# Reordering loads, means, maxima and the closing products of a fused cross-attention and mixing layer

### Which function is being tuned?

```
def layernorm(x): return (x - mean(x)) / sqrt(var(x) + 1e-5)
def fp8(x): scale = 448 / max|x| over the whole tensor; return float8_e4m3(clip(x*scale)) / scale

# x, ctx: (4, 512, 512) float32
x = x + fp8(layernorm(x)) @ fp8(ctx) + mask            # per batch entry
u = layernorm(x)                                       # transposed: l runs over the 4 entries
u = silu(u_prev * conv_w[:,0] + u * conv_w[:,1])       # two taps along l
q, k, v, g = silu(u@Wq), u@Wk, u@Wv, u@Wg              # 16 heads, then a rotation of q and k
route = argmax(softmax(v . router_w)); weights from it and its running count
o = (q_routed . k_routed, causal over l) @ v           # 4 by 4 for each position and head
out = x + (silu(g) * layernorm_per_head(o)) @ Wout
```

### What was edited?

All of x is loaded ahead of ctx, and the last ctx load is split in two. The mean of chunk 1 now comes from VectorE's moments, and that of chunk 4 from a VectorE reduction of pair sums; GpSimd folds four chunks where it folded five. The maxima of ctx stand later in VectorE's program. The dummy TensorE products that stood between the first transposes and the product of the ctx maximum now stand ahead of both, 36 in place of 16. Twenty dummy products are added around the transposes of the first normalised rows. VectorE convolves before it rotates entry 1, and ScalarE evicts v of entry 1 after the two activations that follow. GpSimd adds the mask to x later. At the end, the fourth g projection stands ahead of the first transposes of z, the first output product is cut in two around the transposes of z for l = 2, the four dummy products go away, the transposes for l = 3 come ahead of the output products of l = 2, and ScalarE squares o of entry 3 ahead of the load of its root table.

```diff
-    MOMENTS, TREES = (0,), (3, 4, 5, 6, 7)
+    MOMENTS, PAIRS, TREES = (0, 1), (4,), (3, 5, 6, 7)
-    LOADS = ("x0", "c0", "x1", "c1", "x2", "x3", "x4", "small", "c2", "c3", "c4")
+    LOADS = ("x0", "x1", "x2", "x3", "x4", "small", "c0", "c1", "c2", "c3", "c4", "c5")
-    CTX_LOADS = ((0,), (1,), (2, 3), (4, 5), (6, 7))
+    CTX_LOADS = ((0,), (1,), (2, 3), (4, 5), (6,), (7,))
...
 # ScalarE
             tap_here(1)
-            take_v(1)
             silu_y(2)
             silu_y(3)
+            take_v(1)
...
             take_g(2)
+            take_g(3)
             take_zT(0)
             take_zT(1)
-            take_g(3)
+            square_o(3, 1)
             nc.scalar.activation(root_warm[:, :], half[:, :], ACT.Sqrt)
-            square_o(3, 1)
...
 # VectorE
+            def pair_sums(c):
+                dve.wait_ge(s_x[c], 16)
+                tiles = slice(c * PARTS, (c + 1) * PARTS)
+                for i in range(PARTS):
+                    ins = nc.vector.tensor_tensor_reduce(x1[:, i, 0:D // 2], X[:, c * PARTS + i, 0:D // 2], X[:, c * PARTS + i, D // 2:],
+                                                         1.0, 0.0, ALU.add, ALU.add, rsum[:, c * PARTS + i:c * PARTS + i + 1])
+                link(ins)
+                nc.vector.tensor_scalar(nmean[:, tiles], rsum[:, tiles], -1.0 / D, None, ALU.mult).then_inc(s_own, 1)
...
             moments(0)
-            ctx_max(0)
+            moments(1)
             x_max(0)
-            ctx_max(1)
             x_max(1)
             end_tree(0)
+            pair_sums(4)
             x_max(2)
             end_tree(1)
             x_max(3)
+            x_max(4)
             end_tree(2)
-            x_max(4)
+            ctx_max(0)
             end_tree(3)
             x_max(5)
-            end_tree(4)
             x_max(6)
-            ctx_max(2)
+            ctx_max(1)
...
-            ctx_max(3)
+            ctx_max(2)
...
+            ctx_max(3)
             ctx_max(4)
             ctx_max(5)
             ctx_max(6)
...
+            convolve(1)
             turn(1)
-            convolve(1)
...
 # GpSimd: the two additions of X to xm move from ahead of rstd to behind centre
...
 # TensorE
+            def keep_on(n):
+                pe.wait_ge(s_x1, 1)
+                for _ in range(n):
+                    nc.tensor.matmul(ps_qk[0][:, 0:P], ident16[:, :], ident16[:, :], start=True, stop=True)
...
             pe.wait_ge(s_mask, 2)
+            keep_warm(36)
             turn_own(0)
-            keep_warm(16)
             pe.wait_ge(s_cmax, 1)
...
+            keep_on(6)
             turn_x1(0)
+            keep_on(14)
             project_qk(0)
...
             project_g(2)
+            project_g(3)
             turn_z(0)
             turn_z(1)
-            project_g(3)
-            project_rows()
+            project_rows((0, 1, 2))
             turn_z(2)
-            fill(4)
+            project_rows((3,))
+            turn_z(3)
             project_halves(2)
-            turn_z(3)
             project_halves(3)
```

More of the change, by code:

```diff
@@ L218, in _ @@
                     act.wait_ge(s_xmax, n - 2)
-                if c in MOMENTS:
-                    act.wait_ge(s_own, MOMENTS.index(c) + 1)
+                if c in MOMENTS + PAIRS:
+                    act.wait_ge(s_own, (MOMENTS + PAIRS).index(c) + 1)
                 elif c in TREES:
@@ L667, in _ @@
                                         ALU.add).then_inc(s_tree, 1)
-            for t in range(OWN):
-                pool.wait_ge(s_mask, t + 1)
-                nc.gpsimd.tensor_tensor(xm[:, t, :], xm[:, t, :], X[:, t, :], ALU.add).then_inc(s_xm, 1)
             pool.wait_ge(s_const, 1)
@@ L684, in _ @@
                                     route_dif[:, :, :].broadcast_to([P, K, BLOCK - P]), ALU.mult).then_inc(s_centred, 1)
+            for t in range(OWN):
+                pool.wait_ge(s_mask, t + 1)
+                nc.gpsimd.tensor_tensor(xm[:, t, :], xm[:, t, :], X[:, t, :], ALU.add).then_inc(s_xm, 1)
             def choices(t):
@@ L821, in project_g @@
                 project(ps_g[l], Wg, l, HALF).then_inc(s_G, 1)
[L823 to L826, removed]
             def turn_z(l):
@@ L838, in turn_z, with project_rows @@
                 ins.then_inc(s_zT, 1)
-            def project_rows():
+            def project_rows(blocks):
                 pe.wait_ge(s_wo, 16)
@@ L844, in project_rows @@
                 pe.wait_ge(s_qe, 4)
-                for b in range(K):
+                for b in blocks:
                     h, j = b // 2, b % 2
@@ L849, in project_rows @@
                                                Wo[:, b, :], start=b == 0, stop=b == K - 1)
-                ins.then_inc(s_E, 1)
+                if blocks[-1] == K - 1:
+                    ins.then_inc(s_E, 1)
             def project_halves(l):
```

### Where does the old version spend its time?

How to read it: one execution, slowest core, us unless ns; L and a number is a source line. 1 busy time by engine, 2 the same in 40 slices (tenths; PEclk the granted TensorE clock), 3 DMA queues, 4 the chain that set the end, 5 groups by cost and what they waited for, 6 DMA issues and landing times. The chain is left out here.

```text
span 96.3 us, 1219 instructions; the slowest of 8 cores (93.5 to 96.3 us)
## 1 busy us (share of the span) xinstructions
PE 53.8 (56%) x400; PEld 32.7 (34%) x400; DVE 64.7 (67%) x129; ACT 48.9 (51%) x119; POOL 21.9 (23%) x37
## 2 busy tenths in 40 slices
PE   0000000059000300999894499995999995998880
PEld 0000000021000200999482255652666663525340
DVE  1063654637779999379997995749797799836110
ACT  6022397928887047659999651146242315371100
POOL 0000007299924670000002000011303870000000
PEclk9999999999999999999999759999999999998888
DMA  2979999999999979980000000040000000000211
GB/s 43 267 94 282 386 398 323 308 272 364 344 350 302 310 258 374 361 323 37 3 7 0 0 0 0 14 95 7 0 0 0 0 0 7 0 0 0 109 54 54
DMA packets 3495, 13.84 MB, mean 144 GB/s; under 512 B 801, under 2 KB 1441, under 8 KB 2209
## 3 DMA queue, kind: packets, MB, share of 16 engines
q1 hardware_dynamic: 3490, 13.77, 44.6%
HBM read 12.98 MB, written 0.52 MB: 140 GB/s over the span
## 5 line engine op out<-in xcount | busy, mean ns | idle before, releaser
L720 PE MATMUL bank<-mask_row,ones 1*64 1x512 f32 x8 | 3.7, 1066 | 20.3 <-DMA mask_row<-in_mask 20.3
L233 ACT ACTIVATE squares<-X,nmean 128x512 f32<-128x512 f32 x16 | 11.3, 714 | 4.5 <-DVE nmean L390 4.2
L378 DVE TENSOR_REDUCE cmax<-craw 128x1 f32<-128x1024 f32 x8 | 9.5, 1212 | 3.7 <-DMA craw<-in_ctx 3.7
L792 PE MATMUL bank<-Wqk,y 128*64 128x256 f32 x64 | 9.2, 438 | 2.7 <-ACT y L277 2.7
L372 DVE TENSOR_REDUCE xmax<-squares 128x2 f32<-128x1024 f32 x8 | 9.7, 1212 | 1.2 <-ACT squares L233 1.2
L665 POOL TENSOR_TENSOR tree<-X 128x512 f32<-128x512 f32 x5 | 6.3, 1263 | 16.5 <-DMA X<-in_x 16.5
L257 ACT ACTIVATE ctx_z<-craw,sc 128x2048 fp8e4<-128x2048 f32 x4 | 7.8, 1998 | 1.4 <-DVEq L451 1.4
L720 PEld LDWEIGHTS bank<-mask_row,ones 1*64 1x64 f32 x8 | 0.8, 212 | 21.5 <-issue 21.5
L792 PE MATMUL bank<-Wv,y 128*64 128x264 f32 x64 | 7.7, 388 | 0.0
L792 PE MATMUL bank<-Wg,y 128*64 128x256 f32 x64 | 7.3, 381 | 0.0
L792 PEld LDWEIGHTS bank<-Wqk,y 128*64 128x64 f32 x64 | 5.0, 158 | 6.2 <-ACT y L277 3.4
(11 more groups left out here) (121 smaller groups left out, 117.1 us busy)
## 6 DMA issues: line engine op xcount, KB each, us to landing
X<-in_x SPq DMA_DIRECT2D x3, 1024.0 KB, 15.4
craw<-in_ctx SPq DMA_DIRECT2D x3, 1024.0 KB, 19.2
X<-in_x SPq DMA_DIRECT2D x2, 512.0 KB, 6.8
craw<-in_ctx SPq DMA_DIRECT2D x2, 512.0 KB, 9.0
Wvt<-in_w_v_turned SPq DMA_DIRECT2D x1, 1024.0 KB, 24.1
Wqk<-in_w_qk SPq DMA_DIRECT2D x1, 1024.0 KB, 20.5
Wg<-in_w_g SPq DMA_DIRECT2D x1, 1024.0 KB, 23.2
Wo<-in_w_o SPq DMA_DIRECT2D x1, 1024.0 KB, 24.5
```

The source lines that it names most:

```text
L233: ins = nc.scalar.activation(squares[:, n % 3, i % PARTS, :], X[:, i, :], ACT.Square, bias=nmean[:, i:i + 1], accum_out=None if c in MOMEN ...
L378: return nc.vector.tensor_reduce(cmax[:, h:h + 1], craw[:, h // 2, h % 2 * width:(h % 2 + 1) * width], AX, ALU.max, apply_absolute_value=True)
L720: ins = nc.tensor.matmul(ps_mask[l // 2][rows(l % 2), :], ones[:, 0:TOK], mask_row[:, l, :], start=True, stop=True)
L792: ins = nc.tensor.matmul(ps[rows(h), 0:width], y[:, l // 2, k, rows(l % 2)], w[:, k, h * width:(h + 1) * width], start=k == 0, stop=k == K ...
```

### How long did it take before?

| what | before |
|---|---|
| median time of 2 runs | 98.49 us (97.9 to 99.08) |
| profiled execution, its own time | 98.15 us |
| span of its slowest core (core 3) | 96.3 us |
| spans of the 8 cores | 93.5 to 96.3 us |
| mean granted TensorE clock of the cores | 0.960 to 1.000 of full speed |
| TensorE busy | 53.8 us |
| VectorE busy | 64.7 us |
| ScalarE busy | 48.9 us |
| GpSimd busy | 21.9 us |

### What was predicted before the run?

Up to 42 us one chain from x to the scale sets the time, with VectorE the limit behind the loads. Gains of 1.95 + 1.1 + 0.6 + 1.5 = 5.1 us, less a little for shifted waits, give 93.6 us, range 91.6 to 96.3.

### Did it help?

The kernel now needs 4.5% less time.

The changed kernel takes 93.70 us (median of 11 runs, 93.17 to 94.67) against 98.04 us for the kernel before (10 runs, 97.27 to 99.08). The ratio is 0.9545, with a 95% interval from 0.951 to 0.958.

The account below looks back on a forecast made before the run.

Parts of the forecast that it names:

- four gains: Whole kernel: 1.95 us in the load stage, 1.1 in the projection clock, 0.6 from convolving first, 1.5 at the end; sum 5.1.
- Load stage: Up to the ctx maximum: VectorE limits behind the loads, so the maximum comes at 38.5 in place of 39.5, 1.0 us gained.
- about 15 us: VectorE's work behind the last tree sum: x maxima, seven ctx maxima at 1.21 us each, small steps and two roundings.
- The added moments and pair sums: Load stage: they add about 2.8 us to VectorE's work.
- The product of the maximum: TensorE behind the ctx maximum: the wait behind dummy products, from 39.5 to 40.51 us, goes away, about 0.95 us gained.
- the two load terms: Up to the product of the ctx maximum: 1.0 us from the earlier maximum and about 0.95 from its product, 1.95 us.
- The clock in the projection stage: Projection of entry 0: if the added products keep the clock up, the attention behind it comes about 1.1 us earlier.
- 0.6 for convolving first: Projection stage: convolving first removes about 0.6 of the 0.97 us for which TensorE waited.
- The closing stage: End of the kernel: square ahead of the table load, transposes and eviction under other products; together some 1.5 us.
- The forecast's way to a slower end: x lands no sooner, losing 1.95 us, and the clock falls to 0.72 from 60 to 75 us, costing 5.4; about 100.8 us.

### Why was the prediction right, and where its terms were off?

The kernel was forecast to go from 98.5 to 93.6 us by four gains, and it takes 93.7. The main cause of the faster time is that four waits in a row were shortened on the chain that runs through VectorE and TensorE: in the mean of the eight cores the last addition starts 4.0 us earlier, at 88.44 us instead of 92.44. Of that, the earlier ctx maximum gives 0.86 us, its product going first 0.95 less 0.33 given back, the projection stage 1.28, and the closing stage 1.25. No single part explains it. With the closing order alone put back, the last addition came 1.28 us later; with the dummy products around the transposes taken out, 1.17; with the loads and means put back, 1.83.

*Load stage: 1.0 us forecast at the ctx maximum, with VectorE as the limit.* The limit was named rightly and the size came out: 0.86 us in the mean, although the last tree sum came 4.1 us earlier on the slowest core (27.15 to 23.06 us). But the 0.86 is what a larger gain left after a loss that was not foreseen. The additions that GpSimd now does later fall on VectorE's two roundings: together these take 2.2 to 3.0 us in the changed kernel, where they took 1.37. With only the additions put back, the roundings took 0.68 and 0.69 again and the ctx maximum came at 37.70 us in the mean, 1.5 us earlier than before. With only the loads, means and order of maxima put back, it came 1.67 us later than in the changed kernel and 0.81 later than before. The step that failed is the reading of that move as free: the sum held nothing for it, and it cost 0.64 us at the ctx maximum. From the last tree sum to the ctx maximum the forecast counted about 15 us; it was 14.9 with the additions put back, and 15.5 in the changed kernel. Its own figures, 23.1 and about 15 us, give 38.1 for the ctx maximum rather than the 38.5 that it went on with. The added moments and pair sums were forecast at 2.8 us and took about 4.3 on core 4, for the same reason as the roundings (last section); the last tree sum came at 23.1 us as forecast even so.

The Trainium skill's page "SBUF — State Buffer", section "Who interferes with whom", says that a VectorE instruction with two SBUF inputs contends with a GpSimd instruction that reads SBUF, and that a tensor_reduce does not. The trace agrees: the roundings, with two such inputs, grew to 1.63 us beside the additions, and the maxima, which are reductions, stayed at 1.21 us beside them.

*The product of the maximum: 0.95 us.* The wait went exactly so, from 1.17 to 0.22 us, start to start. The step that failed is that all of it would stay. With no dummies between the first transposes and the maximum, the products that centre Wv come sooner after the idle time. The 16 of them take 3.17 us on the slowest core instead of 2.12; on core 6, where they take 2.96, the clock was granted at 0.50 (1.2 GHz) up to 44 us, with 6 products in the last microsecond of that and 10 in the next. On the slowest core attention begins behind them instead of behind ScalarE's rounding. Going from the product of the maximum to the first projection took 13.9 to 14.8 us where it had been 13.88 on all cores. With sixteen dummies put back between the first transposes and that product it was 13.88 again, and the kernel took 94.02 us beside 93.64.

On the slowest core of each profile the two load terms together brought 0.55 us at the first projection, not the 1.95 of the sum (54.38 to 53.83 us); in the mean of the cores, 1.48.

*The clock in the projection stage: 1.1 us, and 0.6 for convolving first.* Right: on the slowest cores the two together brought 1.73 us (25.72 to 23.99 us from the first projection to the first z). Without the added dummies the first projection took 2.97 to 3.68 us on six cores, instead of 1.95 on all, and the kernel 95.0 us. Three cores had kept the clock even before; there the stage became 0.42 us shorter (24.41 to 23.99), so the 0.6 was a little high. That these 0.42 us come from convolving first is read from the rows, where the later projection waits 0.52 us instead of 0.97; no run put the new order back alone. They do not come from the dummies, since the two cores that kept the clock without them also took 23.98 us. The Trainium skill's page "TensorE: Matmul & The Clock Gate", Part 1, "What's actually happening", says "the default state is throttled, and activity releases the throttle"; the trace agrees, as on core 6 24 dummies took 2.77 us (0.115 each) at a granted clock of 0.50, soon after 4.34 us of idle time, and 14 took 0.95 us (0.068 each) at 1.00 within later work.

*The closing stage: 1.5 us.* Right as a mean of two kinds of cores: 1.03 us where the clock had been full, 1.9 on the two where it had been granted at 0.81 (12.71 and 13.57 to 11.68 us). The square left its place behind the table load, and the transposes for the last product moved under other products, as forecast. The table load itself stays on the chain, 1.28 us.

*The forecast's way to a slower end*, some 100.8 us, asked for x landing no sooner and a lower clock from 60 to 75 us. Neither came: the last tree sum was 4.1 us earlier, and the granted clock of that stretch was 1.00 on all cores, with TensorE busy for 14.48 of 15 us.

That the time came out within 0.1 us is in part luck. The four gains add up to 5.1 us, cut only a little for shifted waits; measured are 4.3, from a kernel before that took 98.04 us in these runs instead of 98.49. On the slowest cores of the two profiles the load terms fell 1.4 us short, the projection stage came out as forecast, and the closing stage gave 0.4 us more.

### What carries over to other kernels?

Read on all cores which ones lose time to the clock: here three ran the projection stage at full clock before the change, and the other five gained what those three gained and the clock besides. When a task is moved on GpSimd, look at what VectorE does at its new time: two-input operations beside it grew from 0.68 to as much as 1.63 us, and putting the additions back alone brought the ctx maximum 0.64 us forward. Filler products have a price where they still run when a product is due: sixteen of them held the product of the maximum back by 0.95 us. Twenty others, around a stretch of transposes and waits, brought the first z 1.17 us closer in the mean, though TensorE still sat idle for 0.96 us between the last of them and the projection.

### What did the hardware show that was not expected?

Moving 2.5 us of GpSimd additions, off the chain in both places, made two VectorE operations of 0.68 us take up to 1.63 us; on core 4 the additions themselves grew from 1.26 us to 1.27 and 1.71. With the additions put back, they stretched a step of 128x16 elements from 0.17 us to between 0.62 and 0.81; in the kernel before they had started just behind that step. The new pair sums met the same: on core 4 the first took 0.43 us, and the second, beside a GpSimd folding that started at 15.36 us, 1.48, while that folding took 1.51 us where others took 1.27.

The granted clock in the records did not always follow the pace of the products. The windows of TensorE in the changed kernel, core 4 and then core 6 (stretch, its length, busy time and products of TensorE, granted clock, DMA share, GB/s):

```profile
40.00:43.00 3.00, 3.00 (x28) 1.00 0.84 317
```

```profile
40.00:43.00 3.00, 3.00 (x27) 0.50 0.81 306
```

Both cores got through the same work at the same pace, and one is recorded at full clock, the other at half. So the mean clock of a core was no guide here (core 4 has 1.000 and the longest span, 92.1 us); durations of equal products were.
